# Feed-forward projections multiplied ahead on chip, the residual projected raw by half, the softmax split by half

**Profile.** The page is one execution under the profiler, slowest core; times in us unless marked ns, Lnnn a source line. Parts: engine busy times, 40 slices in busy tenths (PEclk is TensorE's granted clock), DMA queues, the critical chain, the costliest instruction groups (busy, mean ns, idle before and its releaser), DMA issues.

```text
span 128.0 us, 2663 instructions; the slowest of 8 cores (125.6 to 128.0 us)
## 1 busy us (share of the span) xinstructions
PE 113.9 (89%) x1082; PEld 87.3 (68%) x1082; DVE 71.6 (56%) x185; ACT 49.4 (39%) x119; POOL 26.2 (20%) x43
## 2 busy tenths in 40 slices
PE   5999978999979988999899698889968899999991
PEld 2565656777748865768789377678535587799880
DVE  0521898556462846419979428715014467787861
ACT  4027189688883100031110135014931135664400
POOL 6209993000000000507066032310000200000000
PEclk9999999999999999999999999859999999999998
DMA  3376899600000000000000000000000000000001
GB/s 62 81 171 255 307 380 365 222 0 8 3 0 5 5 0 0 0 0 5 0 0 0 0 0 0 5 0 0 0 0 0 0 5 0 0 3 0 0 0 41
DMA packets 1485, 6.15 MB, mean 48 GB/s; under 512 B 185, under 2 KB 962, under 8 KB 1346
## 3 DMA queue, kind: packets, MB, share of 16 engines
q1 hardware_dynamic: 1250, 5.80, 14.1%
q10 hardware_dynamic: 224, 0.19, 0.5%
HBM read 5.86 MB, written 0.13 MB: 47 GB/s over the span
## 4 chain that ended last, share of the span: by engine, by line
PE 48%; DVE 19%; issue 17%; ACT 7%; POOL 3%; DMA 2%; POOLq 1%; DVEq 0%; ACTq 0%
PE bank L1339 5%; PE spread L1078 5%; PE bank L1057 5%; PE spread L1097 4%; ACT pm L458 3%; PE bank L1310 2%; DMA xin<-x_in_dram 2%; PE bank L1312 2%; PE bank L1285 2%; PE spread L1002 2%; DVE lg L798 2%; DVE prod L390 2%; DVE prod L379 2%; DVE at L821 2%; PE bank L1286 2%
## 5 line engine op out<-in xcount | busy, mean ns | idle before, releaser
L1339 PE MATMUL bank<-idle 128*128 128x128 f32 (+3 forms) x98 | 26.4, 402 | 4.3 <-POOL idle L549 1.3
L1339 PEld LDWEIGHTS bank<-idle 128*128 128x128 f32 x98 | 17.6, 218 | 12.3 <-issue 1.9
L458 ACT ACTIVATE pm<-bank,nmx 128x256 f32<-128x256 f32 x32 | 12.6, 488 | 3.3 <-DVE nmx L740 3.3
L740 DVE TENSOR_REDUCE nmx<-bank 128x2 f32<-128x512 f32 x16 | 10.3, 683 | 6.4 <-PE bank L1065 6.4
L1078 PE MATMUL spread<-w,pm 128*128 128x128 f32 x64 | 9.2, 281 | 2.4 <-ACT pm L458 2.3
L464 ACT ACTIVATE pT<-spread 128x512 f32<-128x512 f32 x16 | 8.9, 595 | 3.5 <-PE spread L1078 3.2
L1057 PE MATMUL bank<-kT,qbd 64*64 64x256 f32 x128 | 9.6, 388 | 0.0
L1078 PEld LDWEIGHTS spread<-w,pm 128*128 128x128 f32 x64 | 6.8, 140 | 3.8 <-ACT pm L458 3.4
L593 POOL TENSOR_TENSOR rs_b<-ve_b,expo 128x4 f32<-128x4 f32 x1 | 1.0, 1042 | 30.5 <-DVE ve_b L779 30.5
L1065 PEld LDWEIGHTS bank<-tkw,qr 64*64 64x64 f32 x128 | 5.0, 133 | 1.9
L1097 PE MATMUL spread<-pT,tv 128*64 128x128 f32 x64 | 5.9, 286 | 0.2 <-issue 0.2
(11 more groups left out here) (264 smaller groups left out, 224.2 us busy)
## 6 DMA issues: line engine op xcount, KB each, us to landing
w<-wpack_dram SPq DMA_DIRECT2D x1, 3944.0 KB, 14.0
tv<-rel_v_rows_dram SPq DMA_DIRECT2D x1, 736.0 KB, 6.8
r<-rpack_dram SPq DMA_DIRECT2D x1, 264.0 KB, 6.9
w<-wpack_dram SPq DMA_DIRECT2D x1, 263.0 KB, 3.0
r<-rpack_dram SPq DMA_DIRECT2D x1, 136.0 KB, 5.4
out_dram<-xo SPq DMA_DIRECT2D x2, 64.0 KB, 1.6
w<-wpack_dram SPq DMA_DIRECT2D x1, 125.0 KB, 3.3
w<-wpack_dram ACTq DMA_DIRECT2D x1, 125.0 KB, 3.8
```

The source lines that it names most:

```text
L458: a = act.activation(pm[:, s % 2, c, j], score_banks[s % 2][c][:, j * S:(j + 1) * S], exp, bias=nmx[:, i:i + 1])
L740: v.tensor_reduce(nmx[:, i:i + 2], score_banks[n % 2][c][:].rearrange("p (j k) -> p j k", j=2), AX_X, ALU.max, negate=True).then_inc(max_r ...
L1339: mm(bank_[:, 0:cols], idle[:, 0:P], idle[:, 0:cols], start=True, stop=True)
```

**Timings so far.**

- time, median of 3 runs: 131.09 us (129.87 to 133.36)
- profiled execution, its own time: 129.87 us
- its span, slowest core: 128.0 us (cores 125.6 to 128.0)
- busy: TensorE, weight load: 113.9 us (89%), 87.3 us
- busy: VectorE, ScalarE, GpSimd: 71.6 us (56%), 49.4 us, 26.2 us
- mean granted TensorE clock, core 3: 0.982
- granted clock, 28 to 80 us, each stretch: 1.00
- granted clock, 80 to 90 us: 0.83

**Task.**

```python
x = x + attention(layernorm(x))            # 16 heads of 8, relative positions
x = x + ffn(layernorm(x))                  # the block below
x = x + taylor_attention(layernorm(x))
x = x + experts(layernorm(x))

def ffn(x):                                # T=256, D=128, H=16, HD=8, L=64
    h = rmsnorm(x, gamma1)
    q = (h @ Wq + bq).reshape(T, H, HD)
    kv = ((h @ Wdown + bdown) @ Wup + bup).reshape(T, H, 2 * HD)
    k, v = split(kv)
    att = softmax(einsum('thd,tgd->thg', q, k) / sqrt(HD))   # heads of one token against each other
    out = einsum('thg,tgd->thd', att, v).reshape(T, D)
    x = x + (out @ Wo + bo)
    h2 = rmsnorm(x, gamma2)
    gate = softmax(h2 @ Wg + bg)
    return x + einsum('td,edf,te->tf', h2, We, gate)
```

**Change tried.** With `centre` = identity - 1/128, the products centre x diag(gamma1) Wdown x Wup and centre x diag(gamma1) Wq are formed on chip during the first attention (`premix`), as is bdown x Wup + bup. The residual is transposed as it is, one chunk at a time (chunk 1 is FIRST, chunk 0 LAST), multiplied by these products, and each row's norm factor is applied, with the bias, as the result leaves PSUM (`qkv`). Moments and root are taken per chunk; the normalised residual is formed on GpSimd (`residual1`). FINISH handles chunk 1 ahead of chunk 0. The softmax is split by chunk: chunk 1's reads its logits in PSUM without ScalarE's copy. The places of the idle matmuls change. `dT` and the normalised `hh` of this block are gone.

```diff
--- before.py
+++ after.py
-FINISH = [("weigh", 0), ("sum_rv", 0), ("weigh", 1), ("back", 0), ("weigh", 2), ("divide", 0), ("turn_out", 0), ("keep_o", 1), ("back", 1),
-          ("divide", 1), ("project_out", 0), ("turn_out", 1), ("project_out", 1)]
-FEED = (once("norm1", "root1", "scale1", "turn1", "down", "up")
-        + [("dot", 2), ("dot_sum", 2), ("dot", 3), ("dot_sum", 3), ("dot", 0), ("dot", 1), ("dot_sum", 0), ("dot_sum", 1), ("soft", 0),
-           ("mix", 2), ("mix_sum", 2), ("mix", 3), ("mix_sum", 3), ("mix", 0), ("mix", 1), ("soft_add", 0), ("mix_sum", 0), ("mix_sum", 1), ("soft_rec", 0),
-           ("mix_scale", 0)]
+FIRST, LAST = 1, 0
+FINISH = [("weigh", 0), ("sum_rv", 0), ("weigh", 1), ("back", FIRST), ("weigh", 2), ("divide", FIRST), ("turn_out", FIRST), ("premix", 1),
+          ("keep_o", LAST), ("back", LAST), ("divide", LAST), ("project_out", FIRST), ("premix", 2), ("turn_out", LAST), ("turn_x", FIRST),
+          ("project_out", LAST)]
+FEED = ([("qkv", FIRST), ("turn_x", LAST), ("dot", 2), ("qkv", LAST), ("residual1", 0), ("dot_sum", 2), ("dot", 3), ("dot_sum", 3), ("dot", 0), ("dot", 1),
+         ("soft", FIRST), ("dot_sum", 0), ("dot_sum", 1), ("soft", LAST),
+         ("mix", 2), ("mix_sum", 2), ("mix", 3), ("mix_sum", 3), ("mix", 0), ("mix", 1), ("soft_add", 0), ("mix_sum", 0), ("mix_sum", 1), ("soft_rec", 0),
+         ("mix_scale", 0)]
...
-        ahead = [("scores", s + 1)] if s + 1 < QUADS else []
+        ahead = [("scores", s + 1)] if s + 1 < QUADS else [("premix", 0)] if s + 1 == QUADS else []
...
-        out_banks = (bank[3], bank[4])
+        out_banks = (bank[4], bank[3])
+        q_banks = (bank[4], bank[7])
         b_a, b_b = bank[6], bank[7]
         b_kv = bank[5], bank[3]
...
+                elif name == "premix" and n == 1:
+                    act.wait_ge(premix_ps, 2)
+                    act.activation(view(up_turned, 0, [[H0, D0], [1, H0]]), view(bank[2], 0, [[1, D0], [D0, H0]]), copy)
+                    act.activation(view(up_turned, E, [[D0, H0], [1, D0]]), view(bank[2], E, [[1, H0], [H0, D0]]), copy)
+                    act.activation(up_flat[:], bank[2][:, 0:2 * E], copy).then_inc(up_ready, 1)
+                elif name == "turn_x":
+                    evict(x1T_ps, nth(n), x1T_ready, b_a[:, n * P:(n + 1) * P], hT[:, n * P:(n + 1) * P])
...
-                if name == "turn1":
-                    act.wait_ge(w_folded, 4)
-                    evict(hT_ps, 1, hT_ready, b_a[:, 0:S], hT[:])
-                elif name == "down":
-                    act.wait_ge(down_ps, 1)
-                    act.activation(dT[0:L], b_a[0:L, 0:S], idn, bias=wc("bdown", p1=L)).then_inc(dT_ready, 1)
-                    act.wait_ge(qd_ps, 1)
-                    act.activation(view(q1, 0, [[1, C * E]]), b_b[:, 0:C * E], copy).then_inc(q1_ready, 1)
-                elif name == "up":
-                    act.wait_ge(kv_ps, C)
-                    act.activation(kv1[:], b_kv[0][:, 0:2 * E], copy).then_inc(kv_ready, 1)
-                elif name == "dot_sum" and n == 3:
-                    act.wait_ge(dot_ps, 2)
-                    act.activation(lg[:, 1], bank[1][:, 0:HH], copy).then_inc(lg_kept, 1)
+                if name == "qkv" and n == LAST:
+                    act.wait_ge(qkv_ready, 4)
+                    act.activation(b_kv[LAST][:, 0:2 * E], kv1[:], copy).then_inc(kv_back, 1)
                 elif name == "soft":
-                    act.wait_ge(l_sub, 1)
-                    act.activation(lg[:], lg[:], exp, scale=float(D0) ** -0.5).then_inc(l_exp, 1)
+                    act.wait_ge(l_sub, nth(n))
+                    act.activation(lg[:, n], lg[:, n], exp, scale=float(D0) ** -0.5).then_inc(l_exp, 1)
...
+                elif name == "premix" and n == 2:
+                    pool.wait_ge(bias_ready, 1)
+                    g.tensor_copy(view(bias_turned, 0, [[H0, D0], [1, H0]]), view(bias_flat, 0, [[1, D0], [D0, H0]]))
+                    g.tensor_copy(view(bias_turned, E, [[D0, H0], [1, D0]]), view(bias_flat, E, [[1, H0], [H0, D0]])).then_inc(bias_ready, 1)
+                elif name == "project_out":
+                    pool.wait_ge(ln_b, 3 * nth(n))
+                    g.tensor_tensor(rs_b[:, 1, n:n + 1], ve_b[:, 1, n:n + 1], expo[:, 0:1], ALU.pow).then_inc(rstd_b, 1)
+                elif name == "residual1":
+                    pool.wait_ge(ln_b, 7)
+                    g.tensor_tensor(rs_b[:, 0], ve_b[:, 0], expo[:, 0:C], ALU.pow).then_inc(rstd_b, 1)
+                    pool.wait_ge(rstd_b, 3)
+                    pool.wait_ge(r_late_in, 16)
+                    for c in range(C):
+                        a = g.tensor_scalar(xl[:, c], x1[:, 0, c], mv_b[:, c, 0:1], rs_b[:, 0, c:c + 1], ALU.subtract, ALU.mult)
+                    a.then_inc(xl_ready, 1)
+                    pool.wait_ge(xl_ready, 1)
+                    g.tensor_tensor(xl[:], xl[:], rbc("fbo", C), ALU.add).then_inc(res_b, 1)
...
-                if name == "root1":
-                    pool.wait_ge(ln_b, 4)
-                    g.tensor_tensor(rs_b[:], ve_b[:], view(expo, 0, [[0, 2], [1, C]]), ALU.pow).then_inc(rstd_b, 1)
-                elif name == "scale1":
-                    pool.wait_ge(xl_ready, 1)
-                    pool.wait_ge(r_late_in, 16)
-
-                    g.tensor_tensor(xl[:], xl[:], rbc("fbo", C), ALU.add).then_inc(res_b, 1)
-                elif name == "dot" and n == BY_POOL:
-                    pool.wait_ge(q1_ready, 1)
-                    pool.wait_ge(kv_ready, 1)
+                if name == "dot" and n == BY_POOL:
+                    pool.wait_ge(qkv_ready, 4)
...
-                for n, gain in (("fWq", "gamma1"), ("fWdown", "gamma1"), ("fWg", "gamma2"), ("fWe", "gamma2"),
+                for n, gain in (("fWg", "gamma2"), ("fWe", "gamma2"),
                                 ("aWv", "gamma3")):
...
-                dve.wait_ge(r_late_in, 16)
-                for dst, src, at in ((up_turned, w, W_AT["fWup"][0]), (bias_turned, r, R_AT["fbkv"][0])):
-                    v.tensor_copy(view(dst, 0, [[H0, D0], [1, H0]]), view(src, at, [[1, D0], [D0, H0]]))
-                    v.tensor_copy(view(dst, E, [[D0, H0], [1, D0]]), view(src, at + E, [[1, H0], [H0, D0]]))
...
+                    elif n == QUADS - 1:
+                        dve.wait_ge(w_in1, 16)
+                        v.tensor_scalar(centre[:], ident, -1.0 / E, None, ALU.add)
+                        for weights in ("fWdown", "fWq"):
+                            a = v.tensor_scalar(wc(weights), wc(weights), wc("gamma1"), None, ALU.mult)
+                        a.then_inc(gains_first, 1)
+                elif name == "premix":
+                    if n == 0:
+                        dve.wait_ge(premix_ps, 1)
+                        v.tensor_copy(down_mix[:], bank[7][0:L, 0:P])
+                        v.tensor_copy(q_mix[:], bank[7][:, P:2 * P]).then_inc(premixed, 1)
+                    elif n == 2:
+                        dve.wait_ge(premix_ps, 3)
+                        dve.wait_ge(r_late_in, 16)
+                        v.tensor_tensor(bias_flat[:], bank[2][:, 2 * E:4 * E], rc("fbkv"), ALU.add).then_inc(bias_ready, 1)
                 elif name == "keep_rv":
                     dve.wait_ge(rv_ps, n + 1)
                     at = W_AT["query_mask"][0]
...
+                    dve.wait_ge(x1_ready, nth(n))
                     v.bn_stats(st_b[:, n], x1[:, 0, n]).then_inc(ln_b, 1)
...
+                    if n == LAST:
+                        v.tensor_scalar(ve_b[:, 0], mv_b[:, :, 1], LN_EPS, None, ALU.add).then_inc(ln_b, 1)
                 else:
                     rest(name, n)
 
             def rest(name, n):
-                if name == "norm1":
-                    dve.wait_ge(ln_b, C)
-                    for c in range(C):
-                        a = v.bn_aggr(mv_b[:, c], st_b[:, c])
-                    a.then_inc(ln_b, 1)
-                    dve.wait_ge(ln_b, C + 1)
-                    v.tensor_scalar(ve_b[:, 0], mv_b[:, :, 1], LN_EPS, None, ALU.add)
-                    v.tensor_scalar(ve_b[:, 1], mv_b[:, :, 1], 1.0 + RMS_EPS, LN_EPS * RMS_EPS, ALU.mult, ALU.add).then_inc(ln_b, 1)
-                elif name == "scale1":
-                    dve.wait_ge(rstd_b, 1)
-                    normed(xl, x1[:, 0], mv_b, rs_b[:, 0]).then_inc(xl_ready, 1)
-                    normed(hh, x1[:, 0], mv_b, rs_b[:, 1]).then_inc(h_ready, 1)
+                if name == "qkv":
+                    k = nth(n)
+                    dve.wait_ge(q1_ps, k)
+                    dve.wait_ge(rstd_b, k)
+                    v.scalar_tensor_tensor(q1[:, n], q_banks[n][:, 0:E], rs_b[:, 1, n:n + 1], rc("fbq"), ALU.mult, ALU.add).then_inc(qkv_ready, 1)
+                    dve.wait_ge(kv_ps, k)
+                    if n == FIRST:
+                        dve.wait_ge(bias_ready, 2)
+                    v.scalar_tensor_tensor(b_kv[n][:, 0:2 * E] if n == FIRST else kv1[:], b_kv[n][:, 0:2 * E], rs_b[:, 1, n:n + 1],
```

(121 more changed lines are left out.)

8 lines of the change are left out of this document (4 added, 4 removed).

**Estimate beforehand.** Bound by the wait chain from last residual add to first head product, then VectorE alone, with one hole at the softmax's exponential; 4.7 us gained, about 1.9 given back, 2.8 remain: 128.2 us, range 126.3 to 130.0.

**Outcome.** The kernel now needs 1.8% less time.

| | before | after |
|---|---|---|
| median, 12 runs each | 131.52 us (128.84 to 133.63) | 126.90 us (126.36 to 129.82) |
| ratio after / before, 95% interval | | 0.9823 (0.9791 to 0.9855) |
| span of the profiled execution, slowest core | 128.0 us | 125.0 us |
| cores at full clock, median span | 125.7 us (16 such spans, 14 later runs) | 122.6 us (53 such spans, 12 runs) |
| busy TensorE, VectorE, ScalarE, GpSimd | 113.9, 71.6, 49.4, 26.2 us | 112.8, 70.2, 49.1, 28.8 us |

The ratio compares only the undisturbed runs, four of 12 before and eleven of 12 after, so it shows less than the two medians, which are 4.6 us apart.

What follows compares the result with a forecast made beforehand.

Steps and rivals of the forecast that it cites:

- The seam: Last residual add to first head product: first product starts near 52.5 instead of 57.20, 4.7 us earlier.
- turn the bias first: On GpSimd: two bias copies, about 0.45 us each, then the root, about 0.7 us; norm factor known near 51.7.
- What comes back: First head product to first mixture product: about 1.9 us of the gain lost, mixture at 62.4 against 65.21.
- hole ahead of the small softmax: VectorE out of products at 56.9, waiting for TensorE's sums of chunk 1's logits, ending near 58.2.
- Beyond that: From the first mixture product on: order as before, so 2.8 us remain; premix matmuls and copies fit into idle time.
- The counter case: TensorE's clock halves during the two sums, 3.8 us each instead of 1.9; time near 132 us; slower given 0.06.

**Why the prediction was right, and where its steps were off.**

The forecast was 128.2 us (126.3 to 130.0) from a gain of 2.8 us, with 0.56 on more than 2% faster. The median is 126.9 us, the ratio 0.9823 (0.9791 to 0.9855), 1.8% faster, and the interval does not say whether that is over 2%. Part of the nearness is luck: the forecast took its 2.8 us off 131.09 us, while the four runs of the kernel before on which the ratio rests have a mean of 129.1 us, and the gain from there is 2.3 us.

**Main cause.** The residual is transposed and multiplied raw, chunk by chunk, and the norm factor is applied as the result leaves PSUM. So transpose, q, k and v no longer wait for moments, root and scaling, but run beside the residual add and the moments. On cores at full clock the way from the attention's first reciprocal to the first head product fell from 11.74 to 6.51 us, and that to the first mixture product from 19.74 to 16.88 us, 2.86 less. Of the two steps that could be taken back alone at full clock, the deferred norm factor is the larger. With the factor put back ahead of the transpose, by chunk, the way to the first mixture product was 19.04 us, 2.16 more (0.82 of it up to the first head product); besides, seven of eight cores fell to half clock (0.50 granted) there, and the kernel took 132.65 us, beside 133.35 us for the kernel before in the same session. With the down and up projections apart again it was 18.08 us, 1.20 more, nearly all of it behind the first head product. Together they are more than 2.86 us because the change also brought losses, told below.

The 5.23 us up to the first head product are not the price of one step: the factor put back alone costs 0.82 us of them, the projections apart 0.08 us. With the factor ahead and both chunks together the first product came 3.1 to 3.6 us later, about 2.7 without the clock's part (an estimate from the core whose clock fell last: 3.08 us late, with k and v matmuls of 0.95 us instead of 0.60). The other 2.5 us or so were taken apart by no run. In that stretch there are one matmul and one eviction fewer, a root of 128x1 (0.58 us) in place of 128x4 (1.04 us), the scaling of the residual by VectorE (0.60 us) which now is GpSimd's, and idle matmuls that are gone. One such pair stood in the way before: on the profiled core the up projection started at 56.50 (its weight load at 56.29), though its operand was there at 55.77 and the q matmuls ended at 55.91. So some 0.4 us of the 5.23 may be theirs, which is not tested.

```profile
55.20 0.71 PE L1168 MATMUL spread<-w,hT 128*128 128x128 f32 x4
55.30 0.47 ACT L472 ACTIVATE dT<-spread,w 64x256 f32<-64x256 f32 x1 [0.74 <-PE spread L1166]
...
55.96 0.70 PE L1339 MATMUL bank<-idle 128*128 128x256 f32 x2
...
56.50 0.59 PE L1174 MATMUL bank<-up_turned,dT 128*128 128x256 f32 x2
```

**The seam, 4.7 us forecast, 5.2 us measured.** The forecast let GpSimd turn the bias first (0.9 us) and take the root after it, so that the norm factor came late. That step was wrong: the list has chunk 1's root first. It took 0.58 us from 47.33 and was done before the last residual add at 48.04. The first scaled eviction then waited only for VectorE's own queue, and the products started 0.5 us earlier than forecast.

**What comes back, 1.9 us forecast, 2.4 us measured.** The mechanism was as forecast: second evictions between the products, idle matmuls between TensorE's sums, VectorE out of work. The forecast's hole ahead of the small softmax, 1.3 us, was 2.27 us: counted from the first reciprocal VectorE ran out of products at 10.64 us instead of 11.43, and the second sum ended at 12.9 us instead of 12.7. The first mixture product came 16.88 us after the first reciprocal; the forecast had 62.4 - 45.47 = 16.93 (45.47 us is that reciprocal on the profiled core before). The two misses nearly cancel, which is luck again. On cores at full clock, with the softmax of both chunks joined again the stretch from first head product to first mixture product was 1.38 us shorter; without the idle matmuls between the sums, which the kernel before did not have there, it was 1.19 us shorter. So the split, taken alone, was a loss, and so were those idle matmuls. Both act on the same wait, and no run has both.

**Beyond that, nothing forecast, nothing measured.** From the first mixture product to its transpose 6.77 us before and 6.76 after, from there to the end 55.57 and 55.54 us. The work done ahead in the attention costs nothing that shows: cores at full clock gained 125.7 - 122.6 = 3.1 us, the stretches account for 5.23 - 2.37 = 2.9 us, and the first reciprocal of a core comes at 43.05 to 43.73 us after and at 42.86 to 45.47 before.

**Why 2.3 us and not 3.1.** Time exceeds the longest core's span by 2.10 to 2.18 us in all 12 runs of the changed kernel. In each of those runs one to three cores had a mean clock under 0.99, and the longest span was 124.2 us or more, 1.6 us above the 122.6 of a core at full clock. On core 1 the clock fell to half at 78 to 84 us, and its last stretch took 57.64 us instead of 55.54 (columns: TensorE, weight load, VectorE, ScalarE, GpSimd busy, then TensorE's granted clock):

```profile
74.00:78.00 4.00, 3.06 (x18) 2.11 (x17) 3.60 (x15) 1.35 (x6) 1.45 (x2) 1.00 0.00 0
78.00:82.00 4.00, 3.53 (x14) 2.79 (x14) 0.80 (x4) 0.39 (x1) 0.69 (x1) 0.52 0.02 4
82.00:84.00 2.00, 2.00 (x9) 1.60 (x9) 1.46 (x3) 0.38 (x1) 0.00 (x0) 0.50 0.00 0
```

The ratio rests on four runs of the kernel before (128.84, 128.88, 128.91 and 129.87 us, mean 129.1) and eleven of the changed one (mean 126.8, 2.3 us less). The kernel before exceeds its longest span by less: 1.87 us in the profiled run and 1.88 to 1.97 in 14 later ones. Less 1.9 us that is a longest span of about 127.2 us before, 1.5 above 125.7, and 124.7 us after, 2.1 above 122.6. So of the 0.8 us that are missing between 3.1 us on cores at full clock and 2.3 us in the times, about 0.6 is the slowest core's lower clock and 0.2 lies outside the spans. The spans of three of those four runs are not on record, so this is an estimate and not shown.

**The counter case**, TensorE's clock at half during the sums, did not come in the changed kernel: that stretch is 10.36 to 10.37 us on all eight cores. It did come on seven of eight cores with the norm factor ahead of the transpose, by chunk, where TensorE had 2.77 us of work in 46 to 50 us instead of 3.38, and on one core with the down and up projections apart.

**What to carry to other kernels.**

Where a row factor (a norm) stands ahead of a matmul and its bias comes after, apply it as the result leaves PSUM: the matmul's chain then starts at the raw value, and the moments run beside it. Fold products of constants ahead into time in which engines wait anyway, and look for what they bring in the queue of the busiest engine, not only ahead of the first consumer. Splitting an elementwise stage by half costs time when the half that goes first is not ready, as here: order the ready work in front, or leave the stage whole. Look, too, at what idle matmuls stand ahead of: here 1.13 us of them between two sums cost 1.19 us.

**What the runs showed of the hardware.**

TensorE's granted clock fell after stretches in which the engine had little to do, though not only there. In the kernel with the norm factor ahead of the transpose and both chunks together, core 2 had 1.68 us of TensorE work in 46 to 50 us and stood at 0.50 (1.2 GHz) in 50 to 54 us; with 3.38 us of work in the same stretch the changed kernel's core 0 kept 1.00 (2.4 GHz). The Trainium skill, page "TensorE: Matmul & The Clock Gate", Part 1, puts it so: "the default state is throttled, and activity releases the throttle." These two runs agree. The work in one stretch does not settle it alone: with 2.77 us of work in 46 to 50 us core 0 of the kernel with the norm ahead by chunk fell to 0.52 and core 5 of the same run stayed at 1.00, and core 0 of the kernel before had 3.58 us of matmuls in that stretch and stood at 0.64 in 50 to 54 us, while the other seven cores stayed at 1.00.

A granted clock of 0.81 was held from 102 to 111 us on, nearly to the end, on four to six cores in each of the five later profiles, and in neither of the first two. The way from the mixture's transpose to the end then took about 57.9 us instead of 55.5. What brought it on is open.
